# Pairs of chunks in the edge stage of a two-layer graph network: one core, Trainium2

## The chip, the cores and the metric

The kernel runs on 1 core of one Trainium2 chip. The metric is the device time of one execution in microseconds (us), median of several. Before the change it is 840.73 us (three runs, 831.94 to 841.73).

## What is computed

Two message-passing layers over 625 nodes and 10000 edges, sorted by destination. Layer 0 is a transformer layer: per-edge attention logits from q[src] and k[dst], a softmax per destination, a sum of v[src], an output projection and an MLP. Layer 1, which the change touches, is cut here to its core (C = F = 128):

```python
xs = x[:, :C] @ W_in2f_s;  xv = einsum('nci,cf->nfi', x[:, C:], W_in2f_v)
sj, vj = xs[idx_j], xv[idx_j]                    # rows of the source node, 4 x 128 numbers
u = r_ij / norm(r_ij);  Yv = Y1_SCALE * u        # unit vector of the edge
W = (h @ Wf2 + bf2) * rcut_ij[:, None]           # the edge's filters, 4 x 128 of them used
m_s = [sj * Y0, (vj . Yv) / sqrt(3)] * W[:, :2F]         # scalar messages
m_v = [sj * Yv, vj * Y0] * W[:, 2F:4F]                   # vector messages, 3 components each
agg = segment_sum(concatenate(m_s, m_v), idx_i)          # sum per destination node
```

The sums then go through two small products and an activation, and are added to the layer's input.

## The kernel before

The edges of layer 1 lie in slots, sorted so that each chunk of 128 slots has destinations in only one of five tiles of 128 nodes. There are CH = 84 chunks. A chunk has two inputs: 259 KB of slot rows from `slots_dram` (a key, the source's index, the unit vector, 4 x 128 filters; ring of WR = 32 buffers, loaded by SyncE), and the source nodes' rows from `x_table`, 256 KB, gathered by GpSimd's indirect DMA into `xg` (ring of XR = 6). In the program's names BIG, HN, H, WO and WP are tensors in which slot rows lie, ARENA holds `xg`, the messages `M` and kept vectors, and O holds one-hot matrices.

The **first pass** goes over the chunks one at a time. For chunk c:

- GpSimd waits for the slot rows, copies the key into `keys` (L630), waits until the buffer of chunk c - 6 has been read (`read_done`) and issues the gather (L633).
- ScalarE makes the first of the three terms of the dot product (L815, `dot_first`), one chunk ahead, and three products of the scalar message with the unit vector (L823).
- VectorE multiplies filters and scalars into `M` (L1257), adds the second and third dot term (L1260, L1265), builds the one-hot matrix of destinations (L1237), and multiplies the last two message parts (L1269). Between L1260 and L1265 it makes, for the chunk before, the two vector parts that the second pass needs (L1246, `keep_vectors`); that is the last reader of the gathered rows and what raises `read_done`.
- TensorE sums with the one-hot matrix as weights: 4 x 128 columns (L1576) as soon as `tu_done` and `oh3_done` allow, then 2 x 128 columns (L1579) after `m_done`. It raises `agg1_mm`, which frees the ring of three message buffers.

Gathered rows count as landed by pairs of chunks, since two gathers share one semaphore: both must be there before the even one starts.

```python
def x_landed(c):
    return S(f"x_in{c % XR // 2}"), 32 * (c // XR + 1)
# GpSimd, chunk c
    if c >= XR:
        pool.wait_ge(S("read_done"), c - XR + 1)
```

The **second pass** builds each chunk's one-hot matrix again from `keys` (VectorE, L1237) and sums the kept vectors with it (TensorE, L1589). The order on each engine is that of the written code; engines meet through semaphores only.

## Time and profile before

| what | value |
|---|---|
| median of the runs | 840.73 us |
| the profiled execution, its time and its span | 840.38 us, 838.6 us |
| busy in the span: TensorE, VectorE, GpSimd, ScalarE | 83%, 68%, 61%, 37% |
| first pass of layer 1, first VectorE to last TensorE instruction | 615.69 to 770.80 us |
| second pass, TensorE | some 774 to 812 us |
| granted TensorE clock, mean | 0.965 of full |

PE is TensorE, PEld its weight load, DVE VectorE, ACT ScalarE, POOL GpSimd, SP SyncE. The first pass is some 155 us of the 838.6, a stretch with limits of its own, so the shares of the whole span say little about it; the views used below are cut to it. The profiled execution is within 0.4 us of the median, so a sum made against it carries over.

### The profile page before, as it was taken

Reading aid. Unit: us, or ns where it says so; the run is one execution under the profiler, and the core shown is the slowest. Engines: PE = TensorE matmul, PEld = TensorE weight load, DVE = VectorE, ACT = ScalarE, POOL = GpSimd, SP = SyncE. Lnnn points to the kernel's source line nnn. Section 1 sums busy time; section 2 is a strip of 40 time slices with the busy share of each in tenths; the row PEclk is TensorE's granted clock in tenths of the full one; section 3 lists DMA queues with packets and bytes.
Section 4 is the critical chain, followed back from the end, with each engine's and each line's share of the span. In section 5 each row is a group of like instructions: output and inputs, shape, how many; then the busy total and the mean of one; then the engine's idle time right before and its main releaser. Section 6 shows DMA issues by size and latency. Waiting matters only on the chain.

```text
span 838.6 us, 9947 instructions
## 1 busy us (share of the span) xinstructions
PE 693.2 (83%) x2801; PEld 400.9 (48%) x2807; DVE 574.0 (68%) x1549; ACT 309.4 (37%) x705; POOL 513.0 (61%) x561
## 2 busy tenths in 40 slices
PE   0099769889999859999879999989647887888996
PEld 0066434356556435555436775444323333434885
DVE  7932651678888588897588243544269999998864
ACT  0021753677777610000142111000046666775021
POOL 6877776677777657777477664732078678663000
PEclk9999989999999979999997999999879999999999
DMA  8310794665557989766779998974968988542001
GB/s 267 106 5 4 243 307 111 224 180 167 180 167 223 367 290 389 204 178 186 198 229 277 248 276 244 236 213 112 381 207 285 293 294 279 182 139 63 1 1 62
DMA packets 88056, 168.06 MB, mean 200 GB/s; under 512 B 26301, under 2 KB 30215, under 8 KB 86753
## 3 DMA queue, kind: packets, MB, share of 16 engines
q1 hardware_dynamic: 46736, 96.65, 33.5%
q0 software_dynamic: 37616, 68.90, 31.4%
q10 hardware_dynamic: 3650, 1.87, 0.8%
q8 instruction: 25, 0.41, 0.2%
q14 instruction: 29, 0.23, 0.1%
HBM read 106.63 MB, written 60.56 MB: 199 GB/s over the span
## 4 chain that ended last, share of the span: by engine, by line
PE 41%; DVE 19%; DMA 18%; POOL 9%; ACT 6%; issue 4%; SPq 2%; ACTq 0%; POOLq 0%; DVEq 0%
PE PS L1488 8%; PE PS L1342 5%; PE PS L1373 4%; PE PS L1546 4%; POOL ARENA L633 4%; PE PS L1589 4%; DMA SLOTS<-w_table 4%; PE PS L1398 2%; DVE ARENA L1269 2%; DMA slots_dram<-ARENA,pos 2%; PE PS L1339 2%; DVE ARENA L1257 2%; DMA ARENA<-x_table,BIG 2%; SPq L510 2%; DMA WP<-w_table 2%
## 5 line engine op out<-in xcount | busy, mean ns | idle before, releaser
L1576 PE MATMUL PS<-ARENA,O 128*128 128x512 f32 x168 | 93.9, 642 | 40.3 <-ACT ARENA L823 35.2
L585 POOL DMA_INDIRECT slots_dram<-BIG,pos x80 | 97.0, 1213 | 33.0 <-issue 28.2
L597 POOL DMA_INDIRECT logit<-s_table,gidx x88 | 84.2, 957 | 30.9 <-issue 26.5
L1488 PE MATMUL PS<-ARENA,O 128*128 128x512 f32 x176 | 96.3, 640 | 2.0 <-DVE ARENA L1158 1.9
L1342 PE MATMUL PS<-wf,WO 128*125 128x512 f32 x160 | 81.8, 614 | 8.7 <-ACT BIG L699 4.1
L1524 PE MATMUL PS<-BIG 128*128 128x320 f32 x256 | 72.2, 446 | 1.6 <-ACT BIG L780 1.6
L1546 PE MATMUL PS<-BIG,ARENA 128*128 128x512 f32 x160 | 72.0, 605 | 0.9 <-ACT ARENA L789 0.9
L1087 DVE TENSOR_REDUCE MAXIMA<-PS 128x8 f32<-128x1024 f32 x44 | 53.8, 1222 | 24.4 <-PE PS L1424 24.3
L633 POOL DMA_INDIRECT ARENA<-x_table,BIG x49 | 56.3, 1148 | 18.8 <-DVE BIG L1246 8.7
L1524 PEld LDWEIGHTS PS<-BIG 128*128 128x128 f32 x256 | 50.3, 197 | 23.4 <-issue 2.2
L618 POOL DMA_INDIRECT ARENA<-v_table,gidx x48 | 50.0, 1041 | 14.6 <-issue 11.3
L1576 PEld LDWEIGHTS PS<-ARENA,O 128*128 128x128 f32 x168 | 27.2, 192 | 65.0 <-issue 63.3
L1490 PEld LDWEIGHTS PS<-logit,O 128*128 128x128 f32 x176 | 33.6, 191 | 42.5 <-issue 42.5
L1579 PEld LDWEIGHTS PS<-ARENA,O 128*128 128x128 f32 x168 | 32.7, 194 | 41.6 <-issue 41.6
L1579 PE MATMUL PS<-ARENA,O 128*128 128x256 f32 x168 | 50.9, 385 | 0.0
L823 ACT ACTIVATE ARENA<-ARENA,BIG 128x128 f32<-128x128 f32 x147 | 47.7, 388 | 1.4 <-DVE ARENA L1257 1.3
L1546 PEld LDWEIGHTS PS<-BIG,ARENA 128*128 128x128 f32 x160 | 30.3, 194 | 36.5 <-issue 35.1
L777 ACT ACTIVATE BIG<-PS 128x512 f32<-128x512 f32 x5 | 2.9, 601 | 110.0 <-PE PS L1510 110.0
L1342 PEld LDWEIGHTS PS<-wf,WO 128*125 128x125 f32 x160 | 25.3, 187 | 26.8 <-ACT BIG L699 8.1
L1373 PE MATMUL PS<-BIG 128*128 128x320 f32 x128 | 36.5, 448 | 1.0 <-ACT BIG L669 1.0
L1421 PE MATMUL PS<-ARENA,ident_b 128*128 128x512 bf16 x88 | 33.4, 379 | 3.5 <-ACT ARENA L747 3.5
L1424 PEld LDWEIGHTS PS<-ARENA,pick 128*128 128x128 bf16 x352 | 27.0, 98 | 16.1 <-issue 5.6
(335 smaller groups left out, 1558.5 us busy)
## 6 DMA issues: line engine op xcount, KB each, us to landing
BIG<-slots_dram SPq DMA_DIRECT2D x49, 259.0 KB, 4.7
w_table<-WP SPq DMA_DIRECT2D x41, 256.0 KB
w_table<-BIG SPq DMA_DIRECT2D x39, 256.0 KB
BIG<-in_L_gnn_W_dram SPq DMA_DIRECT2D x16, 256.0 KB
ARENA<-w_table SPq DMA_DIRECT2D x16, 256.0 KB, 6.7
s_table<-ARENA SPq DMA_DIRECT2D x3, 1280.0 KB, 9.5
WP<-w_table SPq DMA_DIRECT2D x15, 256.0 KB, 7.7
s_table<-ARENA SPq DMA_DIRECT2D x3, 1220.0 KB, 9.5
```

Source lines behind the costliest of these rows:

```text
L585: pool.indirect_dma_start(out=slots_dram[0][:, :], out_offset=bass.IndirectOffsetOnAxis(ap=pos[:, 0, c:c + 1], axis=0), in_=pack[0][:, c, ...
L597: pool.indirect_dma_start(out=logit[:, c, :], out_offset=None, in_=s_table[:, :], in_offset=bass.IndirectOffsetOnAxis(ap=gidx[:, 2, c:c + ...
L618: pool.indirect_dma_start(out=v_buf(c), out_offset=None, in_=v_table[:, :], in_offset=bass.IndirectOffsetOnAxis(ap=gidx[:, 0, c:c + 1], ax ...
L633: pool.indirect_dma_start(out=xg[:, c % XR, :, :].rearrange("p j f -> p (j f)"), out_offset=None, in_=x_table[:, :], in_offset=bass.Indire ...
L1087: dve.tensor_reduce(out=cmax[:, :, c], in_=pair(2 * (c % 2)).rearrange("p (h n) -> p h n", h=H), axis=X_AXIS, op=ALU.max).then_inc(S("max_ ...
L1342: ins = pe.matmul(bank[0:EP, :], hid[g % 2][:, j * EP:(j + 1) * EP], wf2[:, :], start=True, stop=True)
L1373: ins = pe.matmul(PS[:, QK_BANKS[n % 3] + a, 0:NH], wqkv[:, k, b * P:(b + 1) * P], ht[:, k, a * NH:(a + 1) * NH], start=(k == 0), stop=(k ...
L1488: pe.matmul(PS[:, ds(tile, 1), :].rearrange("p a n -> p (a n)"), O[:, m, :], msgs[:, m, :], start=False, stop=False)
L1524: ins = pe.matmul(PS[:, 4 + 2 * (f % 2) + a, 0:NH], w1[:, k, f * P:(f + 1) * P], ht[:, k, a * NH:(a + 1) * NH], start=(k == 0), stop=(k == ...
L1546: ins = pe.matmul(PS[:, t, :], gelu_t[:, f, t * P:(t + 1) * P], w2[:, f, :], start=(f == 0), stop=(f == FT - 1))
L1576: pe.matmul(scatter_bank(tile), O[:, c % 4, :], M[:, c % 3, 0:4, :].rearrange("p m f -> p (m f)"), start=False, stop=False)
L1579: pe.matmul(scatter_half(tile), O[:, c % 4, :], M[:, c % 3, 4:6, :].rearrange("p m f -> p (m f)"), start=False, stop=False).then_inc(S("ag ...
```

## The change

The first pass takes two chunks at a time, pair q = (2q, 2q + 1):

- the three products of VectorE (L1257, L1246, L1269) become one instruction each for both chunks, of twice the columns; the dot terms stay one instruction a chunk;
- the one-hot matrices of a pair are one `tensor_tensor` compare of `iota_n` with `keys`; `keys` is now the slot key minus the slot's local index, made by one GpSimd `tensor_tensor` a pair instead of two copies, and VectorE waits for it (`keyed`);
- ScalarE makes both first dot terms, then six products;
- there are three pairs of message buffers instead of three buffers; TensorE does both chunks' 512-column products, then both 256-column ones;
- `read_done` rises once a pair, and GpSimd waits for it once a pair and then issues two gathers. XR stays 6, so the ring of gathered rows is three pairs. SyncE's ring of slot rows stays 32 chunks, waited for once a pair.

The second pass makes its one-hot matrices by pairs too.

```diff
-        M = carve(3 * 7 * C).rearrange("p (w m f) -> p w m f", w=3, m=7)
+        M = carve(6 * 7 * C).rearrange("p (w m f) -> p w m f", w=6, m=7)
...
# SyncE
-                if c >= WR:
-                    sp.wait_ge(S("read_done"), c - WR + 1)
-                    sp.wait_ge(S("agg1_mm"), c - WR + 1)
-                    sp.wait_ge(S("keyed"), c - WR + 1)
+                if c >= WR and c % 2 == 0:
+                    sp.wait_ge(S("read_done"), (c - WR) // 2 + 1)
+                    sp.wait_ge(S("agg1_mm"), c - WR + 2)
+                    sp.wait_ge(S("keyed"), (c - WR) // 2 + 1)
...
# GpSimd
-                pool.wait_ge(*w_landed(c))
-                pool.tensor_copy(out=keys[:, c:c + 1], in_=w_buf(c)[:, 0:1]).then_inc(S("keyed"), 1)
-                if c >= XR:
-                    pool.wait_ge(S("read_done"), c - XR + 1)
+                if c % 2 == 0:
+                    pool.wait_ge(*w_landed(c + 1))
+                    pool.tensor_tensor(out=keys[:, c:c + 2], in0=w_pair(c // 2)[:, :, 0], in1=local[:, 1, c:c + 2],
+                                       op=ALU.subtract).then_inc(S("keyed"), 1)
+                    if c >= XR:
+                        pool.wait_ge(S("read_done"), (c - XR) // 2 + 1)
...
# ScalarE
-            def dot_first(c):
+            def dots_first(q):
...
+                act.wait_ge(*x_landed(2 * q + 1))
+                if q >= 3:
+                    act.wait_ge(S("agg1_mm"), 2 * (q - 2))
+                for z in range(2):
+                    ins = act.activation(m_pair(q)[:, z, 4, :], x_pair(q)[:, z, 1, :], ACT.Copy, scale=unit(2 * q + z, 0))
+                ins.then_inc(S("dot_a"), 1)
...
+            for q in range(CH // 2):
+                if q + 1 < CH // 2:
+                    dots_first(q + 1)
+                act.wait_ge(S("t_done"), q + 1)
+                for z in range(2):
+                    for i in range(3):
+                        ins = act.activation(m_pair(q)[:, z, 1 + i, :], m_pair(q)[:, z, 6, :], ACT.Copy, scale=unit(2 * q + z, i))
+                    ins.then_inc(S("tu_done"), 1)
...
# VectorE
-                dve.tensor_scalar(O[:, c % 4, :], iota_n[:, :], local[:, 1, c:c + 1], key, ALU.add, ALU.is_equal).then_inc(S("oh3_done"), 1)
+            def pair_hots(q):
...
+                dve.tensor_tensor(out=O[:, 2 * (q % 2):2 * (q % 2) + 2, :],
+                                  in0=iota_n[:, :].unsqueeze(1).to_broadcast([P, 2, P]),
+                                  in1=keys[:, 2 * q:2 * q + 2].unsqueeze(2).to_broadcast([P, 2, P]),
+                                  op=ALU.is_equal).then_inc(S("oh3_done"), 1)
...
+            for q in range(CH // 2):
+                W, x, m = filters(q), x_pair(q), m_pair(q)
+                dve.wait_ge(*x_landed(2 * q + 1))
+                if q >= 3:
+                    dve.wait_ge(S("agg1_mm"), 2 * (q - 2))
+                dve.tensor_tensor(out=m[:, :, 0:7:6, :], in0=W[:, :, 0, :, :], in1=x[:, :, 0:1, :].to_broadcast([P, 2, 2, C]),
+                                  op=ALU.mult).then_inc(S("t_done"), 1)
+                dve.wait_ge(S("dot_a"), q + 1)
+                for z in range(2):
+                    dve.scalar_tensor_tensor(out=m[:, z, 4, :], in0=x[:, z, 2, :], scalar=unit(2 * q + z, 1), in1=m[:, z, 4, :],
+                                             op0=ALU.mult, op1=ALU.add).then_inc(S("dot"), 1)
+                if q:
+                    keep_vectors(q - 1)
+                dve.wait_ge(S("dot"), 4 * q + 2)
...
+                dve.wait_ge(S("keyed"), q + 1)
+                if q >= 2:
+                    dve.wait_ge(S("agg1_mm"), 2 * (q - 1))
+                pair_hots(q)
+                dve.wait_ge(S("dot"), 4 * q + 4)
+                dve.tensor_tensor(out=m[:, :, 4:6, :], in0=W[:, :, 1, :, :], in1=x[:, :, 0:2, :], op=ALU.mult
+                                  ).then_inc(S("m_done"), 1)
...
# TensorE
+                pe.wait_ge(S("oh3_done"), q + 1)
+                for z in range(2):
+                    pe.wait_ge(S("tu_done"), 2 * q + z + 1)
+                    pe.matmul(scatter_bank(tiles[z]), O[:, 2 * (q % 2) + z, :], m_pair(q)[:, z, 0:4, :].rearrange("p m f -> p (m f)"),
+                              start=False, stop=False)
+                pe.wait_ge(S("m_done"), q + 1)
+                for z in range(2):
+                    pe.matmul(scatter_half(tiles[z]), O[:, 2 * (q % 2) + z, :], m_pair(q)[:, z, 4:6, :].rearrange("p m f -> p (m f)"),
+                              start=False, stop=False).then_inc(S("agg1_mm"), 1)
```

VectorE, in the middle of the first pass, before: one chunk is six instructions (of two chunks here, from the first product of the one to the last of the other).

```order
L1257 TENSOR_TENSOR ARENA<-WO,ARENA 128x2x128 [waits x_in0]
L1260 SCALAR_TENSOR_TENSOR ARENA<-ARENA,WO 128x128 [waits dot_a]
L1246 TENSOR_TENSOR BIG<-ARENA,WO 128x256 [waits m_done]
L1265 SCALAR_TENSOR_TENSOR ARENA<-ARENA,WO 128x128 [waits dot]
L1237 TENSOR_SCALAR O<-iota_n,local,WO 128x128
L1269 TENSOR_TENSOR ARENA<-WO,ARENA 128x256 [waits dot]
L1257 TENSOR_TENSOR ARENA<-WO,ARENA 128x2x128 [waits x_in1]
```

The same place after; L1273 is the first product, L1277 and L1283 the dot terms, L1265 now `keep_vectors`, L1257 now the one-hot pair, L1290 the last product.

```order
L1273 TENSOR_TENSOR ARENA<-HN,ARENA 128x2x2x128 [waits x_in1]
L1277 SCALAR_TENSOR_TENSOR ARENA<-ARENA,HN 128x128 [waits dot_a]
L1277 SCALAR_TENSOR_TENSOR ARENA<-ARENA,HN 128x128
L1265 TENSOR_TENSOR BIG<-ARENA,WO 128x512 [waits m_done]
L1283 SCALAR_TENSOR_TENSOR ARENA<-ARENA,HN 128x128 [waits dot]
L1283 SCALAR_TENSOR_TENSOR ARENA<-ARENA,HN 128x128
L1257 TENSOR_TENSOR O<-iota_n,keys 128x256 [waits keyed]
L1290 TENSOR_TENSOR ARENA<-HN,ARENA 128x2x256 [waits dot]
```

Twelve instructions for two chunks became eight; `keep_vectors` of the pair before is the fourth of them.

GpSimd, in the middle of the first pass, before: each gather has its own wait for a free buffer.

```order
L630 COPY keys<-BIG 128x1 [waits w_in2]
L633 DMA ARENA<-x_table,BIG 128x512 [waits read_done]
L630 COPY keys<-BIG 128x1 [waits w_in2]
L633 DMA ARENA<-x_table,BIG 128x512 [waits read_done]
L630 COPY keys<-BIG 128x1 [waits w_in2]
```

The same place after.

```order
L646 TENSOR_TENSOR keys<-BIG,local 128x2 [waits w_in2]
L650 DMA ARENA<-x_table,BIG 128x512 [waits read_done]
L650 DMA ARENA<-x_table,BIG 128x512
L646 TENSOR_TENSOR keys<-BIG,local 128x2 [waits w_in2]
L650 DMA ARENA<-x_table,BIG 128x512 [waits read_done]
```

The odd chunk's gather now stands behind the even one's in the same release, and both behind one wait.

## Rows read from the trace of the kernel before

**Rows 1.** Stretches: length, busy us (instructions) of each engine, granted clock, DMA share, GB/s.

```profile
core 0: us, PE busy (x) PEld busy (x) DVE busy (x) ACT busy (x) POOL busy (x), PEclk, DMA share, GB/s
332.00:350.00 18.00, 18.00 (x69) 10.02 (x67) 14.92 (x34) 0.00 (x0) 13.90 (x14) 1.00 0.78 244
...
620.00:700.00 80.00, 63.67 (x177) 30.91 (x176) 79.41 (x264) 54.44 (x176) 62.67 (x89) 1.00 0.89 288
720.00:750.00 30.00, 26.10 (x69) 11.49 (x68) 30.00 (x102) 23.38 (x69) 20.80 (x34) 1.00 0.50 149
...
430.00:440.00 10.00, 4.96 (x17) 2.25 (x16) 9.07 (x23) 3.60 (x10) 8.17 (x7) 0.97 0.79 200
440.00:449.00 9.00, 6.70 (x15) 4.30 (x16) 8.82 (x17) 2.79 (x5) 6.71 (x5) 0.50 0.98 280
```

**Rows 2.** Groups, 640 to 740 us: busy, mean ns | idle before, and its releasers.

```profile
L1576 PE MATMUL PS<-ARENA,O 128*128 128x512 f32 x110 | 61.2, 639 | 18.0 <-ACT ARENA L823 15.8 <-DVE O L1237 2.2
...
L1257 DVE TENSOR_TENSOR ARENA<-BIG,ARENA 128x256 f32<-128x256 f32 x37 | 15.3, 414 | 1.2 <-DMA ARENA<-x_table,BIG 0.9 <-PE PS L1579 0.3
L815 ACT ACTIVATE ARENA<-ARENA,BIG 128x128 f32<-128x128 f32 x37 | 14.7, 397 | 20.8 <-DMA ARENA<-x_table,BIG 14.2 <-PE PS L1579 5.1 <-DMA ARENA<-x_table,WP 1.5
```

**Rows 3.** Timeline of VectorE, one chunk: start, duration, instruction.

```profile
679.64 0.41 DVE L1257 TENSOR_TENSOR ARENA<-HN,ARENA 128x256 f32<-128x256 f32 x1
679.98 0.34 DVE L1260 SCALAR_TENSOR_TENSOR ARENA<-ARENA,HN 128x128 f32<-128x128 f32 x1
680.24 0.41 DVE L1246 TENSOR_TENSOR ARENA<-ARENA,WO 128x256 f32<-128x256 f32 x1
680.58 0.34 DVE L1265 SCALAR_TENSOR_TENSOR ARENA<-ARENA,HN 128x128 f32<-128x128 f32 x1
...
681.44 0.41 DVE L1257 TENSOR_TENSOR ARENA<-HN,ARENA 128x256 f32<-128x256 f32 x1
```

**Rows 4.** The same operation with 512 columns, in layer 0 (groups, whole span).

```profile
L1158 DVE TENSOR_TENSOR ARENA<-ARENA,logit 128x512 f32<-128x512 f32 x48 | 32.9, 686 | 2.1 <-DMA ARENA<-v_table,gidx 2.1
```

**Rows 5.** Timelines: gathers of chunks 40 and 41, ScalarE's wait, VectorE's start on 40.

```profile
680.92 0.98 POOL L633 DMA_INDIRECT ARENA<-x_table,H  x1 [0.56 <-DVE ARENA L1246]
...
682.72 0.97 POOL L633 DMA_INDIRECT ARENA<-x_table,H  x1 [0.57 <-DVE ARENA L1246]
...
687.69 0.40 ACT L815 ACTIVATE ARENA<-ARENA,H 128x128 f32<-128x128 f32 x1 [1.22 <-DMA ARENA<-x_table,H]
...
688.62 0.41 DVE L1257 TENSOR_TENSOR ARENA<-H,ARENA 128x256 f32<-128x256 f32 x1
```

**Rows 6.** Gathers, median us to landing: 640:700, 718:750, 332:350, 309:331.

```profile
ARENA<-x_table,BIG POOLq DMA_INDIRECT x22, 4.9
...
ARENA<-x_table,BIG POOLq DMA_INDIRECT x6, 3.4
...
ARENA<-v_table,gidx POOLq DMA_INDIRECT x8, 3.8
...
ARENA<-v_table,gidx POOLq DMA_INDIRECT x12, 7.0
```

**Rows 7.** Timeline of GpSimd: indirect DMAs one behind the other.

```profile
302.60 0.99 POOL L613 DMA_INDIRECT slots_dram<-WP,pad_pos  x1 [0.30 <-issue]
303.89 0.96 POOL L613 DMA_INDIRECT slots_dram<-WP,pad_pos  x1 [0.30 <-issue]
```

**Rows 8.** Timelines: the pass's first and last ScalarE work, and its last TensorE work.

```profile
615.69 0.69 ACT L815 ACTIVATE ARENA<-ARENA,WO 128x128 f32<-128x128 f32 x2 [15.78 <-DMA ARENA<-x_table,WO]
...
766.72 1.91 ACT L823 ACTIVATE ARENA<-ARENA,BIG 128x128 f32<-128x128 f32 x6
...
769.35 1.02 PE L1576 MATMUL PS<-ARENA,O 128*128 128x512 f32 x2
...
770.21 0.59 PE L1579 MATMUL PS<-ARENA,O 128*128 128x256 f32 x2
```

**Rows 9.** The chain that ended last, between the two passes.

```profile
773.26 1.02 DVE O L1237 x4
```

More of the change, by code:

```diff
@@ L234, in gnn_two_layer_kernel @@
         assert H * PAIRS <= SW
-        kept += [MAXIMA[:, n * 2 * C:(n + 1) * 2 * C] for n in range(2 * SW // (2 * C))]
+        kept_pairs = [home[:, n * 4 * C:(n + 1) * 4 * C].rearrange("p (z i f) -> p z i f", z=2, i=2) for home in
+                      (PART2, ARENA[:, AGG_END:], MAXIMA[:, :], SLOTS[:, :], brow[:, :]) for n in range(home.shape[1] // (4 * C))]
         def homes(*places):
@@ L265, in gnn_two_layer_kernel @@
         w2sv = sb("w2sv", [P, 2, C])
-        w_homes = [home[:, n * SW:(n + 1) * SW] for home in
-                   (WO[:, :, :].rearrange("p k n -> p (k n)"), HN, H0, BIG[:, 0:KT * NP + FT * D])
-                   for n in range(home.shape[1] // SW)]
-        assert len(w_homes) >= WR - 1 and CH % XR == 0
-        w_homes += [WP[:, n * SW:(n + 1) * SW] for n in range(3)]
-        assert len(w_homes) >= WR and WR % 8 == 0 and CH - WR <= len(kept)
+        w_pairs = [home[:, 2 * n * SW:2 * (n + 1) * SW].rearrange("p (z w) -> p z w", z=2) for home in
+                   (WO[:, :, :].rearrange("p k n -> p (k n)"), HN, H0, BIG[:, 0:KT * NP + FT * D], WP)
+                   for n in range(home.shape[1] // (2 * SW))]
+        assert len(w_pairs) >= WR // 2 and WR % 8 == 0 and XR % 2 == 0 and CH % XR == 0 and (CH - WR) // 2 <= len(kept_pairs)
         PS = ctx.enter_context(nc.psum_tensor("PS", [P, 8, 512], F32))
@@ L401, in x_landed, with w_pair, filters, vectors_kept @@
             return S(f"x_in{c % XR // 2}"), 32 * (c // XR + 1)
-        def vector_kept(c):
-            return (kept[c] if c + WR < CH else w_part(c)[:, 0:2 * C]).rearrange("p (i f) -> p i f", i=2)
+        def w_pair(q):
+            return w_pairs[q % (WR // 2)]
+        def filters(q):
+            return w_pair(q)[:, :, W1:SW].rearrange("p z (b f a) -> p z a b f", b=2, a=2)
+        def vectors_kept(q):
+            if 2 * q + WR < CH:
+                return kept_pairs[q]
+            return w_pair(q)[:, :, W1:W1 + 2 * C].rearrange("p z (i f) -> p z i f", i=2)
+        def m_pair(q):
+            return M[:, 2 * (q % 3):2 * (q % 3) + 2, :, :]
+        def x_pair(q):
+            return xg[:, 2 * q % XR:2 * q % XR + 2, :, :]
         def quad_jobs(k, half):
@@ L1272, in _ @@
+            keep_vectors(CH // 2 - 1)
             dve.wait_ge(S("agg1_closed"), 1)
@@ L1274, in _ @@
                             ).then_inc(S("agg1_half"), 1)
-            dve.wait_ge(S("keyed"), CH)
-            for c in range(4):
-                one_hot(c, keys[:, c:c + 1])
+            for q in range(2):
+                pair_hots(q)
             for t in range(0, NT, 2):
@@ L1280, in _ @@
                                 ).then_inc(S("agg_sb"), 1)
-            for c in range(4, CH):
-                dve.wait_ge(S("agg2_mm"), c - 3)
-                one_hot(c, keys[:, c:c + 1])
+            for q in range(2, CH // 2):
+                dve.wait_ge(S("agg2_mm"), 2 * (q - 1))
+                pair_hots(q)
             dve.wait_ge(S("agg1_closed"), 2)
```

78 lines of the change are left out of this document (18 added, 60 removed).

## The prediction

> **What bounds the kernel now.** I read the page's list of groups first, for where the first pass of layer 1 lies (615.7 to 770.8 us), and then only views cut to it. The table of stretches [rows 1] shows VectorE busy for 79.4 of 80 us and later for 30.0 of 30, TensorE for about 80 and 87% of the same time, and the DMA engines at a share of 0.89 up to about 710 us, while slot rows are still loaded, and of 0.50 behind it. The groups [rows 2] say who waits: TensorE for ScalarE's products, ScalarE 14 us for gathered rows, VectorE next to nothing, 1.2 us in 100. So VectorE sets the pace. One chunk is 1.80 us, from product to product (679.64 to 681.44) [rows 3]; a pair is 3.60.
>
> How far off the next limit is can be seen for chunks 40 and 41 [rows 5]. The second gather is issued at 682.72, ScalarE, which waits for it, goes on at 687.69, 4.97 us later, and VectorE starts chunk 40 at 688.62. The rows came 0.9 us before they were needed. That margin is what the argument turns on.
>
> **VectorE's work.** The spacings are what counts, since the end of one instruction overlaps the next [rows 3]: 0.34 us behind a 256-column product, 0.26 behind a 128-column dot term; the other three of the chunk share the remaining 0.86, again 0.26, 0.26 and 0.34. A product of 512 columns lasts 0.686 us against 0.412 [rows 3, 4], 0.27 more, so its spacing is 0.61. A pair after the change is three of these (1.83), four dot terms (1.04) and one compare of 256 columns (0.34, taken as a product of that size; 0.26 would be half its columns at the old form's rate, and 0.41 the full duration): 3.21 us against 3.60. That is 0.39 a pair, 16.4 us over 42 pairs, if nothing else comes to bound it. TensorE does not: a chunk is 0.86 us for the wide product (769.35 to 770.21) and 0.43 for the narrow one, half of the 0.86 as it has half the columns [rows 8], 2.58 a pair. ScalarE does not: two first dot terms 0.69 and six products 1.91 [rows 8], 2.6 a pair. The new order on TensorE moves work between instants at which it is idle; cost nothing, cover its idle 1.0 us a pair.
>
> **The gathers.** This is the part that gets dearer. The ring of gathered rows stays six chunks, now three pairs, and a buffer is given back only when `keep_vectors` has read both of its chunks, one iteration later. Follow one release in steady state, from the start of iteration q - 2:
>
> - the first product, then two dot terms. They need ScalarE's two terms, 0.69 [rows 8], which start at the same landing as VectorE does when rows are late, so 0.70 instead of 0.61; plus 2 x 0.26 makes 1.22.
> - `keep_vectors` of pair q - 3 with 512 columns, 0.69: 1.91.
> - GpSimd's start behind it. Now the product at 680.24 ends at 680.65 and the gather starts at 680.92 [rows 3, 5], 0.27: 2.18.
> - the even chunk's gather, and behind it the odd one's. Indirect DMAs one behind the other start 1.29 us apart [rows 7]. I take 1.28: 3.46.
> - from issue to landing of the odd one, call it L. Then iteration q can start.
>
> So two iterations last at least 3.46 + L, and VectorE's 3.21 a pair is reached only with L below 2.96 us. Medians of L in this trace [rows 6]: 4.9 with slot rows being loaded, 3.4 without, 3.8 for layer 0's gathers of the same size issued back to back at a DMA share of 0.78 [rows 1], and 7.0 where the DMA engines are full. Before the change the same loop had room: even and odd gathers are released one at a time, five and four chunks ahead, so that 4 x 1.80 = 7.2 us stand against some 1.1 (to the end of L1246) + 0.3 + L, and the 0.9 us of margin above is what is left.
>
> Loaded part: 1040 KB a pair took a share of 0.89 at 3.60 us a pair; at about 3.9 the share is 0.82, a little above the 0.78 at which L was 3.8 and below the 0.89 at which it was 4.9. I take 4.4 (an estimate between these two rows, nearest the middle since two slot loads now start together), bounds 3.9 and 4.9. That makes 7.86 for two pairs, 3.93 a pair, 0.33 more than now. Unloaded part: L = 3.4, bounds 3.3 and 3.8: 6.86, 3.43 a pair, 0.17 less than now.
>
> **The other edits.** The wait for `keyed` is met: GpSimd makes the keys of pair q before it waits for the buffer of that pair. VectorE's new wait for TensorE ahead of the one-hot pair: TensorE can begin pair n when ScalarE is done with it, and ScalarE, in program order, first waits for the rows of pair n + 1. So from the start of iteration n + 1: 0.69, six products to about 2.6, then the second wide and two narrow products, 4.3 at the latest; the one-hot pair that needs this stands 2.1 us into iteration n + 2, at 5.5 or later. It costs nothing as long as a pair lasts over 2.2 us. Message buffers of three pairs are free even earlier. SyncE asks for slot rows two chunks at a time, 16 pairs ahead, so they are not late. In the second pass four one-hot instructions stand on the chain between the passes, 1.02 us [rows 9], and two of 0.34 take their place: 0.3 us saved; the rest of that pass is TensorE's and stays.
>
> One rule of the Trainium skill is held against this. "DMA: Bandwidth & Descriptors", section "Anatomy of one DMA — SWDGE (gpsimd) path", gives about 2.0 us plus bytes over 436 GB/s for a DMA issued by GpSimd, which for a 256 KB gather is an estimate of 2.6 us; with that as L the change would be bound by VectorE, the first rival below. The trace differs: 3.4 to 4.9 us, and the measurement decides.
>
> **The sum.** Against the profiled execution, 840.38 us. Pair 0 starts at 615.69 [rows 8] as now. Pair 1 at 619.0 and pair 2 at 622.3, whose gathers need no release. Pair 3 needs pair 0's buffers: 619.0 + 3.46 + 4.4 = 626.9. Then two pairs at a time: slot rows are still loaded up to about pair 27 (chunks 0 to 51, pairs 0 to 25, each free a buffer for one of the last 52 loads), 12 x 7.86 = 94.3, pair 27 at 721.2. Seven times 6.86 = 48.0 more: pair 41 at 769.2. Its end is longer than now, as ScalarE has 0.69 for its dot terms, the six products of pair 40 and six of its own (1.9 each) before TensorE's last 1.7: 6.1 us, so the pass ends at 775.3 instead of 770.8 (770.21 + 0.59) [rows 8]. That is 4.5 us more, less 0.3 from the second pass: 844.6, and with the 0.35 us between this execution and the median, 845 us. With the low bounds of L the pass ends at 768.1 (837), with the high ones at 784.6 (854).
>
> **Rivals.**
> - **VectorE stays the bound; gathers are hidden.** For it: ScalarE's waits for gathers are not VectorE's today, and rows arrive in time. Against it: L would have to be below 2.96, and no row of rows 6 is. Pair 41 would start at 615.8 + 41 x 3.21 = 747.4, the end 5.4 later at 752.8: 840.4 - 18.0 - 0.3 = 822 us.
> - **The transfers released together collide.** Two slot loads and two gathers, 1040 KB, are now set free within about a pair. If the odd gather sees the full DMA engines, L is nearer to the 7.0 of the full stretch than to 4.4; with 6.0 a loaded pair is 4.73 us, and the pass ends at about 796: 865 us. It becomes over 2% slower from an L of about 5.4 on. Against it: the mean share falls, and the back-to-back gathers at 0.78 showed 3.8.
> - **TensorE's clock falls.** It stood at the higher level (1.00) with TensorE busy 80% [rows 1]; it was 0.97 while TensorE was busy for 5.0 of 10 us and 0.50, the lower level, in the 9 us behind. At 2.58 of 3.93 us it would be busy 66%, between these. At the lower level a pair takes 5.16 us of TensorE, 1.2 over the loop; over 2% slower would need ten or more pairs of this on top of the forecast, some 50 us of low clock: about 860 us.
> - That the change does not do what it says is excluded by the order above.
>
> **How the numbers follow.** Forecast (gather loop, 836 to 854): 0.67. VectorE bound, 822: 0.12. Collision, 865: 0.12. Clock, about 860: 0.09. Two per cent, which is also what a measurement of this kernel can tell from none, is 16.8 us: 824 to 857.5. Faster by over 2%: most of the first rival, 0.10. Slower by over 2%: the other two, 0.19. The range reaches from the forecast's low bound halfway to the first rival, and up to the clock's: 827 to 861.
>
> **What would show it.** In the changed kernel's profile: VectorE's pair of about 3.2 us of work, with idle time in front of the first product (L1273) released by the gathers' DMA in most pairs, which is now 1.2 us in 100; a pair every 3.9 us before about 720 us and every 3.4 behind; ScalarE's first dot terms waiting for the same landings; GpSimd's second gather 1.3 us behind the first; a DMA share near 0.82. I would be wrong if L in back-to-back pairs is under 3, if the gathers' starts come earlier than `keep_vectors` suggests, or if the compare costs more than 0.41.

## The result, and the profile after

The changed kernel takes 878.81 us (median of 10 runs, 864.11 to 884.68), the kernel before 840.34 us on the same chip (10 runs, 831.94 to 847.54). The ratio is 1.039, with a 95% interval of 1.032 to 1.046: slower by 4%. All ratios here compare only the fast executions of both kernels, leaving out those over 1.5% above the fastest, so this one is below the quotient of the two medians, 1.046. The forecast was 845 us with a range up to 861.

The profiled execution took 872.68 us, with a span of 870.9 against 838.6 before. The difference of 32.3 lies in the first pass of layer 1. Before, it ran from 615.69 to 770.80, 155.1 us. Now it runs from 613.87 to about 803.2, 189.3 us, which is 34.2 longer; the pass begins 1.8 us earlier, and what follows it takes 67.7 us as before (67.8). The first view is the table of stretches of the changed kernel, which answers to [rows 1]: length, busy us of TensorE, its weight loads, VectorE, ScalarE and GpSimd, the granted clock, the DMA share, GB/s.

```profile
620.00:700.00 80.00, 58.98 (x143) 30.51 (x142) 59.28 (x143) 43.62 (x144) 54.17 (x54) 0.86 0.70 228
...
620.00:780.00 160.00, 117.03 (x289) 60.04 (x288) 120.23 (x289) 87.74 (x289) 112.26 (x109) 0.88 0.65 205
```

VectorE, busy for 79.4 of 80 us before, now works 59.3 of them. No engine is full, and the DMA share fell from 0.89 to 0.70. So no engine is short of throughput; the pass waits on a loop. The groups of 640 to 740 us, which answer to [rows 2], name it (busy, mean ns | idle before, and its releasers):

```profile
L1598 PE MATMUL PS<-ARENA,O 128*128 128x512 f32 x91 | 53.2, 711 | 26.1 <-ACT ARENA L843 26.1
L833 ACT ACTIVATE ARENA<-ARENA,BIG 128x128 f32<-128x128 f32 x32 | 11.1, 394 | 32.7 <-DMA ARENA<-x_table,BIG 32.7
L1273 DVE TENSOR_TENSOR ARENA<-BIG,ARENA 128x512 f32<-128x512 f32 x16 | 11.1, 691 | 15.2 <-DMA ARENA<-x_table,BIG 15.2
```

VectorE's first product of a pair (L1273) and ScalarE's first dot terms (L833) wait for gathered rows, 15 and 33 us in this window alone, and TensorE waits behind ScalarE. This is the gather loop of the forecast. It is only longer than forecast, and GpSimd's timeline with VectorE's beside it, for one release of a buffer, says where (start us, us, engine, line, op):

```profile
721.07 0.69 DVE L1265 TENSOR_TENSOR brow<-ARENA,BIG 128x512 f32<-128x512 f32 x1
721.67 0.61 DVE L1283 SCALAR_TENSOR_TENSOR ARENA<-ARENA,BIG 128x128 f32<-128x128 f32 x2
722.20 0.42 DVE L1257 TENSOR_TENSOR O<-iota_n,keys 128x256 f32<-128x256 f32 x1
722.53 0.68 DVE L1290 TENSOR_TENSOR ARENA<-BIG,ARENA 128x512 f32<-128x512 f32 x1
723.89 0.69 DVE L1273 TENSOR_TENSOR ARENA<-BIG,ARENA 128x512 f32<-128x512 f32 x1 [0.68 <-DMA ARENA<-x_table,BIG]
...
722.02 2.03 POOL L650 DMA_INDIRECT ARENA<-x_table,BIG  x1 [1.48 <-DVE brow L1265]
724.36 1.04 POOL L650 DMA_INDIRECT ARENA<-x_table,BIG  x1 [0.30 <-issue]
```

`keep_vectors` (L1265) ends at 721.76 and GpSimd starts the even gather at 722.02, 0.26 later, as forecast (0.27). But that gather occupies GpSimd for 2.03 us, against 0.97 and 0.98 in [rows 5]. Its whole middle lies under the compare and the last product (L1257, L1290), two `tensor_tensor` instructions with no gap between them; the last one ends at 723.21, and the gather is done 0.84 us behind that. Where the next pair's product follows without a gap as well, it lasts longer still:

```profile
743.48 0.61 DVE L1283 SCALAR_TENSOR_TENSOR ARENA<-ARENA,BIG 128x128 f32<-128x128 f32 x2
744.00 0.42 DVE L1257 TENSOR_TENSOR O<-iota_n,keys 128x256 f32<-128x256 f32 x1
744.34 0.68 DVE L1290 TENSOR_TENSOR ARENA<-BIG,ARENA 128x512 f32<-128x512 f32 x1
744.94 0.68 DVE L1273 TENSOR_TENSOR ARENA<-BIG,ARENA 128x512 f32<-128x512 f32 x1
745.54 0.61 DVE L1277 SCALAR_TENSOR_TENSOR ARENA<-ARENA,BIG 128x128 f32<-128x128 f32 x2
...
743.83 2.63 POOL L650 DMA_INDIRECT ARENA<-x_table,WP  x1 [1.48 <-DVE BIG L1265]
746.77 1.07 POOL L650 DMA_INDIRECT ARENA<-x_table,WP  x1 [0.30 <-issue]
```

Three `tensor_tensor` in a row, 744.00 to 745.6, and the gather ends at 746.46, 0.92 behind the start of the next dot term (L1277). By GpSimd's timeline, of the 39 even gathers that wait for a release 15 took 0.96 to 1.16 us, 15 took 1.65 to 2.03, and 9 took 2.63; the forecast had 0.98 for each. In 22 of the 24 long ones the compare starts 0.17 or 0.18 us into the gather; the other two began 0.02 and 0.21 us behind its start and took 1.84 and 1.65. No gather of this length stood in the trace before. The summaries of the gathers by source show it (those with rows in BIG, both gathers of a pair; min, median, max ns), of the changed kernel:

```profile
L650 POOL DMA_INDIRECT ARENA<-x_table,BIG x50: 942/1066/2634, 627.5 to 790.1; - x50
```

and of the kernel before:

```profile
L633 POOL DMA_INDIRECT ARENA<-x_table,BIG x49: 969/1012/1528, 628.1 to 760.7; - x49
```

The rest of the loop came out near the forecast. L, from a gather's issue to its landing, has a median of 4.6 us in 640 to 700 us and 3.6 in 750 to 780, by the DMA issues (both gathers of a pair, those of the largest group). The line for 640 to 700 us:

```profile
ARENA<-x_table,BIG POOLq DMA_INDIRECT x15, 4.6
```

Two smaller things. The waits from 620 to 795 us (total, times, longest) show what VectorE waits for other than rows:

```profile
DVE O L1257 <- PE PS L1602: 4.3, 5, 1.8
DVE O L1257 <- POOL keys L646: 2.4, 3, 0.8
```

And the last pair, which starts at 794.36, meets TensorE at its lower level, granted 0.53 of the higher, in the 3.6 us behind an idle time of 2.22:

```profile
796.00:799.60 3.60, 3.42 (x4) 1.51 (x5) 2.46 (x6) 2.56 (x9) 0.00 (x0) 0.53 0.00 0
799.60:803.20 3.60, 3.60 (x13) 2.29 (x13) 0.00 (x0) 0.00 (x0) 0.00 (x0) 1.00 0.02 5
```

Four wide products take 3.59 us there and 1.88 at the higher level, 1.7 of the 2.7 us by which this last pair is longer than the 6.1 forecast.

### The profile page after: what moved, and what is told of

The parts are those of the page before. It is cut to its first block, busy times and chain, and to the rows that moved or that the text cites. A ratio compares the mean times of both kernels' runs of the same rounds, so it can differ in the third digit from the quotient of the medians.

```text
span 870.9 us, 9583 instructions
## 1 busy us (share of the span) xinstructions
PE 702.3 (81%) x2801; PEld 406.9 (47%) x2807; DVE 551.6 (63%) x1339; ACT 304.6 (35%) x705; POOL 525.6 (60%) x519
## 4 chain that ended last, share of the span: by engine, by line
PE 42%; DMA 19%; DVE 12%; POOL 9%; ACT 7%; SPq 6%; issue 5%; POOLq 0%; ACTq 0%; DVEq 0%
PE PS L1509 8%; PE PS L1567 6%; SPq L525 6%; POOL ARENA L650 6%; PE PS L1363 5%; DMA ARENA<-x_table,BIG 5%; PE PS L1612 4%; PE PS L1394 4%; DMA slots_dram<-ARENA,pos 3%; PE PS L1419 2%; PE PS L1360 2%; DMA ARENA<-w_table 2%; PE PS L1445 1%; PE PS L1442 1%; DVE ARENA L1277 1%
## 5 line engine op out<-in xcount | busy, mean ns | idle before, releaser
L1598 PE MATMUL PS<-ARENA,O 128*128 128x512 f32 x168 | 98.7, 718 | 61.3 <-ACT ARENA L843 61.2
L1509 PE MATMUL PS<-ARENA,O 128*128 128x512 f32 x176 | 97.2, 645 | 1.2 <-DVE ARENA L1178 1.1
L650 POOL DMA_INDIRECT ARENA<-x_table,BIG x50 | 68.5, 1369 | 31.4 <-DVE BIG L1265 13.0
L1598 PEld LDWEIGHTS PS<-ARENA,O 128*128 128x128 f32 x168 | 34.4, 221 | 100.1 <-issue 98.6
L1545 PE MATMUL PS<-BIG 128*128 128x320 f32 x256 | 70.9, 441 | 1.6 <-ACT BIG L797 1.6
L1257 DVE TENSOR_TENSOR O<-iota_n,keys 128x256 f32<-128x256 f32 x84 | 35.3, 421 | 24.1 <-PE PS L1612 17.3
L1602 PEld LDWEIGHTS PS<-ARENA,O 128*128 128x128 f32 x168 | 35.9, 214 | 28.5 <-issue 25.6
L1602 PE MATMUL PS<-ARENA,O 128*128 128x256 f32 x168 | 47.3, 408 | 0.0
L1394 PE MATMUL PS<-BIG 128*128 128x320 f32 x128 | 35.0, 434 | 1.2 <-ACT BIG L686 1.2
```

What stands on the lines that cost most here:

```text
L650: pool.indirect_dma_start(out=xg[:, c % XR, :, :].rearrange("p j f -> p (j f)"), out_offset=None, in_=x_table[:, :], in_offset=bass.Indire ...
L1394: ins = pe.matmul(PS[:, QK_BANKS[n % 3] + a, 0:NH], wqkv[:, k, b * P:(b + 1) * P], ht[:, k, a * NH:(a + 1) * NH], start=(k == 0), stop=(k ...
L1509: pe.matmul(PS[:, ds(tile, 1), :].rearrange("p a n -> p (a n)"), O[:, m, :], msgs[:, m, :], start=False, stop=False)
L1545: ins = pe.matmul(PS[:, 4 + 2 * (f % 2) + a, 0:NH], w1[:, k, f * P:(f + 1) * P], ht[:, k, a * NH:(a + 1) * NH], start=(k == 0), stop=(k == ...
L1598: pe.matmul(scatter_bank(tiles[z]), O[:, 2 * (q % 2) + z, :], m_pair(q)[:, z, 0:4, :].rearrange("p m f -> p (m f)"), start=False, stop=False)
L1602: pe.matmul(scatter_half(tiles[z]), O[:, 2 * (q % 2) + z, :], m_pair(q)[:, z, 4:6, :].rearrange("p m f -> p (m f)"), start=False, stop=Fal ...
```

## The experiments

Theory A: while VectorE runs `tensor_tensor` instructions back to back, GpSimd's indirect DMA makes no progress, so the even gather lasts 2.0 or 2.6 us, and through the loop the pass gets longer. Its rivals blame TensorE (its new order, its clock), the transfers, or only the late release of the ring. In the expectations A is this theory; what the other names mean stands in each text. Each ratio is to the kernel before, run on the same chip.

### One-hot pair by `tensor_scalar`

```diff
+            def single_hots(q):
+                for z in range(2):
+                    ins = dve.tensor_scalar(O[:, 2 * (q % 2) + z, :], iota_n[:, :],
+                                            keys[:, 2 * q + z:2 * q + z + 1], None, ALU.is_equal)
+                ins.then_inc(S("oh3_done"), 1)
...
-                pair_hots(q)
+                single_hots(q)
```

> The changed kernel, with one edit undone in kind: in the first pass the two one-hot matrices of a pair are again two tensor_scalar instructions of 128 columns (key against iota), not one tensor_tensor. Theory A (GpSimd's indirect DMA makes no progress while VectorE runs tensor_tensor instructions back to back, and gets in at a tensor_scalar, a dot term or idle time): the even chunk's gather falls from 2.0 or 2.6 us to about 1.0, the odd one starts 1.3 us behind it instead of 2.05 on average, a pair goes from 4.45 to about 3.9 us, and the time from 879 to 848 to 856. Rival B (the gather is long because two are released together or because their rings are busy, whatever VectorE runs): gathers stay at 2.0 to 2.6 us, and the time stays at 876 to 884, VectorE having 0.2 us more a pair.

854.18 us, ratio 1.022 (1.014 to 1.030), against 1.039 for the changed kernel. The timeline, VectorE and GpSimd:

```profile
722.24 0.61 DVE L1289 SCALAR_TENSOR_TENSOR ARENA<-ARENA,BIG 128x128 f32<-128x128 f32 x2
722.77 0.47 DVE L1258 TENSOR_SCALAR O<-iota_n,keys 128x128 f32<-128x128 f32 x2
723.16 0.68 DVE L1296 TENSOR_TENSOR ARENA<-BIG,ARENA 128x512 f32<-128x512 f32 x1
...
722.60 1.09 POOL L650 DMA_INDIRECT ARENA<-x_table,BIG  x1 [1.48 <-DVE brow L1271]
723.99 0.95 POOL L650 DMA_INDIRECT ARENA<-x_table,BIG  x1 [0.30 <-issue]
```

The gather starts at the same place of the pair and lasts 1.09 us; from the even to the odd one it is 1.39 on average. Of the gathers that wait for a release none takes over 1.35; one before them, at 617.60, took 2.18 under the last and the first product. A pair fell from 4.56 to 4.10 us (loaded, from the start of pair 2 to that of pair 26) and from 4.33 to 3.71 (unloaded, pairs 26 to 41); the same ranges hold below. From the odd gather's issue to its landing it was 4.45 and 3.82 us on average, against 4.37 and 3.78 in the changed kernel: this did not get shorter, which speaks against the transfers. By the ratios a little under half of the slowdown is gone (1.022 against 1.039).

### The kernel before, with its one-hot by `tensor_tensor`

```diff
-                pool.tensor_copy(out=keys[:, c:c + 1], in_=w_buf(c)[:, 0:1]).then_inc(S("keyed"), 1)
+                pool.tensor_tensor(out=keys[:, c:c + 1], in0=w_buf(c)[:, 0:1], in1=local[:, 1, c:c + 1], op=ALU.subtract).then_inc(S("keyed"), 1)
...
-                dve.tensor_scalar(O[:, c % 4, :], iota_n[:, :], local[:, 1, c:c + 1], key, ALU.add, ALU.is_equal)
+                dve.wait_ge(S("keyed"), c + 1)
+                dve.tensor_tensor(out=O[:, c % 4, :], in0=iota_n[:, :],
+                                  in1=keys[:, c:c + 1].to_broadcast([P, P]), op=ALU.is_equal)
```

> The kernel before, with one part of the change alone: each chunk's one-hot matrix in the first pass is a tensor_tensor compare of iota with a key that GpSimd has made (key minus local index); chunks, rings, orders as before. Theory A: behind each keep_vectors the compare, the last product and the next chunk's first product are three tensor_tensor in a row, so a gather takes about 1.8 us instead of 0.98; with its key and gaps GpSimd needs about 2.3 us a chunk, more than VectorE's 1.80, and becomes the bound: 860 to 880 us. Rival B: gathers stay at 0.98 us and the time at 840 (835 to 845).

837.13 us, ratio 0.999 (0.995 to 1.003). Five of the 84 gathers lengthened to 1.70 or 1.71 us. One of them in the timeline:

```profile
680.65 0.28 DVE L1242 TENSOR_TENSOR O<-iota_n,keys 128x128 f32<-128x128 f32 x1
...
680.73 1.71 POOL L633 DMA_INDIRECT ARENA<-x_table,H  x1 [0.23 <-DVE ARENA L1252]
```

The median of the largest group went from 1.01 to 1.25. The time did not move, so A's expectation of the time failed, and so did the 1.8 us that it expected of each gather: others began at the same place, 0.08 us behind the start of the compare with both products behind it, and took 1.03. That the time stayed has a reason in the loop: here gathers are released four and five chunks ahead, GpSimd (70.5 of 80 us busy, by the table of stretches) just kept up, and the new compare takes 0.20 us of VectorE in place of 0.26. A longer gather costs only where a short loop runs through it.

### A ring of eight chunks under the changed kernel

```diff
-    XR = 6
+    XR = 8
...
+        SPARE = sb("SPARE", [P, 4 * C])
```

> The changed kernel with a ring of four pairs of gathered rows instead of three (two more homes for kept vectors make room). By the loop of the prediction three pairs, not two, then stand against keep_vectors to landing: (1.9 + 0.3 + 2.1 + 4.5) / 3 = 2.9 us a pair, under VectorE's 3.3. Theory A: VectorE now hardly idles, so the blocks of tensor_tensor stay, GpSimd has two gathers and a key a pair at 2.6 + 0.3 + 1.1 + 0.5 at worst and about 3.5 on average: 835 to 845 us. Rival B (only the ring counts, the gathers' length is latency like any other): a pair is 3.3 us, 826 to 834. If the ring is not what holds the change back: 870 or more.

835.53 us, ratio 0.996 (0.991 to 1.000): a pair fell to 3.80 and 3.29 us. Up to pair 29 some gathers are still as long as in the changed kernel, up to 2.63 us; they are off the loop.

```profile
L651 POOL DMA_INDIRECT ARENA<-x_table,BIG x50: 942/1082/2634, 622.3 to 752.1; - x50
```

This shows that the loop through the release is what made the changed kernel slower; the time is at the lower end of A's range and 1.5 us above B's, and does not tell these two apart. It also shows a limit of A. From pair 31 on all eleven even gathers took 1.09 or 1.10 us, though three `tensor_tensor` follow without a gap, in the order and at the distances that went with 2.63 us above:

```profile
744.38 0.41 DVE L1258 TENSOR_TENSOR O<-iota_n,keys 128x256 f32<-128x256 f32 x1
744.71 0.68 DVE L1291 TENSOR_TENSOR ARENA<-H,ARENA 128x512 f32<-128x512 f32 x1
745.32 0.68 DVE L1274 TENSOR_TENSOR ARENA<-BIG,ARENA 128x512 f32<-128x512 f32 x1
...
744.20 1.09 POOL L651 DMA_INDIRECT ARENA<-x_table,BIG  x1 [0.23 <-DVE H L1266]
```

### TensorE chunk by chunk

```diff
                 for z in range(2):
                     pe.wait_ge(S("tu_done"), 2 * q + z + 1)
                     pe.matmul(scatter_bank(tiles[z]), ...)
-                pe.wait_ge(S("m_done"), q + 1)
-                for z in range(2):
+                    pe.wait_ge(S("m_done"), q + 1)
                     pe.matmul(scatter_half(...)
```

> The changed kernel with TensorE's order undone: for each chunk of a pair the 512-column product and behind it the 256-column one, the second chunk's wide product behind the first chunk's narrow one. Theories A and B: TensorE waits for ScalarE in any case and the ring of three message pairs has room, so nothing changes, 873 to 884 us. Rival C (the order, through the bursts it makes and the lower clock, is what costs): back by 10 us or more, 868 or less.

877.01 us, ratio 1.044 (1.035 to 1.054), which the changed kernel's interval overlaps. An effect of TensorE's order does not stand out of the noise, and the 10 us or more of rival C are not there.

### Buffers released at once: `keep_vectors` behind the pair's own last product

```diff
-                if q:
-                    keep_vectors(q - 1)
                 dve.wait_ge(S("dot"), 4 * q + 2)
...
                                   ).then_inc(S("m_done"), 1)
+                keep_vectors(q)
```

> The changed kernel with keep_vectors of a pair directly behind that pair's last product, instead of in the next iteration; all else, the tensor_tensor compare too, as changed. The buffers are released about 1.6 us plus VectorE's wait for rows earlier, at about 3.5 us into the pair's own iteration; from there 0.3 + 1.3 to 2.0 + 4.4 to the landing, against three pairs. Theory A (the gather loop with its blocked first gather is the bound): the loop gives (3.5 + 0.3 + 1.7 + 4.4) / 3 = 3.3 us a pair, VectorE itself 3.4, so 828 to 838 us. If something other than the loop (TensorE's clock, the compare, the message ring) holds the changed kernel back: 860 or more.

834.82 us, ratio 0.995 (0.991 to 1.000). With the ring of six, the release one iteration earlier is worth as much as two more chunks of ring. Most of the even gathers take 1.17 us here and none over 1.39; they now start under VectorE's first product with a dot term close behind. So this run opens the loop in two ways, by the earlier release and by the shorter gather. The edit has a price: `keep_vectors` now waits for the product just ahead of it and the second dot terms for the first, some 0.12 us each by VectorE's timeline, which makes a full pair 3.44 us.

### `tensor_scalar` again, but behind the last product

```diff
-                single_hots(q)
                 dve.wait_ge(S("dot"), 4 * q + 4)
                 dve.tensor_tensor(out=m[:, :, 4:6, :], ...).then_inc(S("m_done"), 1)
+                single_hots(q)
```

> The kernel with two tensor_scalars a pair (854 us), its instructions all the same but the two tensor_scalars moved behind the pair's last product: behind keep_vectors then stand two dot terms, the 512-column product, the tensor_scalars. Theory A (a tensor_tensor in front of it keeps the gather out, a tensor_scalar or idle time lets it in): the even gather goes from 1.1 to about 1.7 us, a pair from 3.95 to 4.25 us, and the time to 862 to 872. Rival D (what mattered in that kernel was one tensor_tensor fewer, or a shorter VectorE pair, not what stands directly behind the release): nothing changes, 850 to 858.

858.34 us, ratio 1.026 (1.018 to 1.034): at the edge of the 850 to 858 of the other theory, not A's 862 to 872. The even gather stayed at 1.09 us though it meets a `tensor_tensor` of 512 columns:

```profile
715.49 0.60 DVE L1289 SCALAR_TENSOR_TENSOR ARENA<-ARENA,BIG 128x128 f32<-128x128 f32 x2
716.23 0.69 DVE L1295 TENSOR_TENSOR ARENA<-BIG,ARENA 128x512 f32<-128x512 f32 x1
716.84 0.47 DVE L1258 TENSOR_SCALAR O<-iota_n,keys 128x128 f32<-128x128 f32 x2
...
715.84 1.09 POOL L650 DMA_INDIRECT ARENA<-x_table,BIG  x1 [0.83 <-DVE brow L1271]
```

The product now waits for the dot terms: it starts at 716.23, and the terms ended at 716.09. The compare used to cover that wait. So A had to be narrowed: a small gap, here 0.14 us, is enough to let the gather in, and it is kept out only by instructions without a gap between them. Another reading fits this run as well: with the gap the product starts 0.39 us into the gather, and in the changed kernel the long gathers had their first `tensor_tensor` at 0.18 us or sooner.

### The changed kernel's own instructions, compare and last product swapped

```diff
-                pair_hots(q)
                 dve.wait_ge(S("dot"), 4 * q + 4)
                 dve.tensor_tensor(out=m[:, :, 4:6, :], ...).then_inc(S("m_done"), 1)
+                pair_hots(q)
```

> The changed kernel, instructions all the same (tensor_tensor compare, ring of three pairs), with the compare moved behind the pair's last product. That product waits for the dot terms, so behind keep_vectors' two dot terms VectorE has a gap of some 0.2 us before it, as the kernel with the tensor_scalars behind the product showed, where the gather took 1.09 us though a tensor_tensor of 512 columns followed the gap. Theory A as it now stands (a gather is kept out as long as tensor_tensor instructions follow without a gap, and any gap, dot term or tensor_scalar lets it in): the even gather takes 1.1 us instead of 2.0 or 2.6, and the time falls from 879 to 850 to 862. Rival E (tensor_tensor as the form of the compare is what keeps it out, by its broadcast operands or its reads of the keys that GpSimd has written): gathers stay at 2.0 us and more in most pairs, and the time at 870 or more.

853.49 us, ratio 1.023 (1.016 to 1.030), below the whole interval of the changed kernel. Not one instruction was changed, only an order, and a wait of VectorE was uncovered:

```profile
718.02 0.61 DVE L1283 SCALAR_TENSOR_TENSOR ARENA<-ARENA,BIG 128x128 f32<-128x128 f32 x2
718.76 0.69 DVE L1289 TENSOR_TENSOR ARENA<-BIG,ARENA 128x512 f32<-128x512 f32 x1
719.37 0.42 DVE L1257 TENSOR_TENSOR O<-iota_n,keys 128x256 f32<-128x256 f32 x1
...
718.38 1.09 POOL L650 DMA_INDIRECT ARENA<-x_table,BIG  x1 [2.77 <-DVE brow L1265]
719.77 1.44 POOL L650 DMA_INDIRECT ARENA<-x_table,BIG  x1 [0.30 <-issue]
```

Every even gather took 0.97 to 1.10 us, and none of any kind over 1.46. A pair is 4.13 and 3.76 us. This tells the narrowed theory from "a `tensor_tensor` compare is dearer than a `tensor_scalar` one", and from a cost of the compare's form in general (rival E). It does not tell the gap from the later start of the product, 0.38 us into the gather.

### Combinations

Ring of eight with the `tensor_scalar` pair, twice, on two chips:

> The changed kernel with four pairs of gathered rows and the one-hot matrices by tensor_scalar. Theory A: GpSimd is let in at the tensor_scalars, its gathers are 1.1 us, and VectorE's own work of 3.3 to 3.4 us a pair is the bound: 830 to 838 us, and GpSimd's busy time in the pass falls by 10% or more against the four pairs alone. Rival B: as with four pairs alone plus VectorE's 0.05 us a pair for the dearer compare, 836 to 840.

> The kernel with four pairs and tensor_scalar compares once more (828.5 us, ratio 0.991), on the same chip and beside the kernel before with a ring of eight. If pairs save VectorE's time and the ring only lets them: 826 to 832 us, ratio 0.985 to 0.995, below the kernel before with a ring of eight. If the ring alone is worth it: the two are the same.

828.53 us, ratio 0.991 (0.987 to 0.996), and 824.24 us, ratio 0.982 (0.977 to 0.988); both are a little faster than expected. In the first a pair takes 3.51 and 3.25 us, and VectorE is full again (30.00 of 30 us). GpSimd's busy time in 620 to 780 us fell from 114.2 us to 104.5, by 8.5%, not quite the 10% of A. Two gathers still took 2.31 and 2.92 us, at 679.11 and 681.72. The second stretch:

```profile
720.00:750.00 30.00, 26.32 (x75) 13.24 (x75) 30.00 (x83) 22.82 (x76) 23.17 (x26) 1.00 0.56 160
```

Ring of eight with `keep_vectors` behind the pair's own product, and ring of eight with the compare behind the last product:

> The changed kernel with both cures: four pairs of gathered rows, and keep_vectors directly behind the pair's last product. Theory A: neither the ring nor the release bounds; VectorE's 3.3 to 3.4 us a pair does, or GpSimd, kept out by tensor_tensors that now follow without idle time. 822 to 834 us, not below the 822 of the forecast's first rival. Rival B: the same, so this run does not tell them apart; it is the candidate for the fastest version.

> Four pairs of gathered rows and the compare (tensor_tensor) behind the pair's last product. Theory A: the 0.2 us gap in front of the product lets a gather in once a pair, so GpSimd keeps up; VectorE's pair is 3.2 us of work plus 0.2 of the gap: 826 to 836 us, close to the 828.5 of four pairs with tensor_scalars. Rival E: as four pairs alone plus the gap, 836 to 842.

832.29 us, ratio 0.995 (0.991 to 1.000), and 839.77 us, 0.994 (0.985 to 1.004): neither is clearly better than the ring alone. The second's interval is wide, and by its time it does not decide between A and E; its even gathers took 1.25 us at most, which is A's side. With the loop opened VectorE is nearly full (78.4 of 80 us in the first of the two), and a pair takes 3.44 and 3.45 us, which is VectorE's 3.2 us of work and the waits that are uncovered.

The kernel before with a ring of eight, so that the ring is not credited to the pairs:

> The kernel before, chunk by chunk, with a ring of eight gathered chunks instead of six; two homes of kept vectors moved, and after the first pass VectorE and ScalarE also wait for the last keep_vectors before they write over the rows. Its VectorE was busy throughout the pass, so more room in the ring should give nothing: 834 to 841 us, ratio within 0.5% of 1. If it is 830 or less, the ring and not the pairs is what makes the kernels with four pairs faster.

834.26 us, ratio 0.997 (0.994 to 1.000). The ring is worth at most 0.6% there. The best version, pairs with the ring of eight and `tensor_scalar`, took 824.24 us on the same chip, 1.2% under that, and the intervals of the two ratios do not meet.

## Why the prediction was wrong

**The step that failed** is the term "the even chunk's gather, and behind it the odd one's ... I take 1.28". It was taken from [rows 7], two indirect DMAs behind one another, without regard to what VectorE ran beside them, and used in a place where VectorE runs `tensor_tensor` instructions of 256 and 512 columns, with both inputs in SBUF, back to back beside the first. From the even to the odd gather it was 2.05 us on average in the loaded part (pairs 3 to 26) and 2.13 in the unloaded (27 to 41), by the timeline. The long gathers also made GpSimd late for the next release, so that the step before it, 0.27, became 0.53 and 0.71. Over half as many loops as pairs:

- gathers' spacing and start, loaded: (0.77 + 0.26) / 2 x 24 = 12.4 us
- the same, unloaded: (0.85 + 0.44) / 2 x 15 = 9.7
- L with the start behind it, 4.53 and 3.96 against 4.4 and 3.4: 1.6 and 4.2

That is 27.9 us; from the first pair's start to the last one's it was 180.5 us against 153.5 forecast, 27.0 more. The 22 us of the first two lines are the failed term. The runs bear this out: with `tensor_scalar` compares it was 160.7 us from the first pair's start to the last one's, and with compare and product swapped 161.9, so 19.8 and 18.6 of the 27.0 us came back with the gathers' length. The time is then 853 to 854 us, in the range and 9 over the forecast.

**Could it be seen before?** The trace of before held the sign. A gather that started under a `tensor_tensor` followed by another took 1.44 us where its fellows in [rows 5] took 0.97 and 0.98; GpSimd's and VectorE's timeline of before:

```profile
690.25 1.44 POOL L633 DMA_INDIRECT ARENA<-x_table,BIG  x1 [0.16 <-issue]
...
690.10 0.41 DVE L1269 TENSOR_TENSOR ARENA<-H,ARENA 128x256 f32<-128x256 f32 x1
690.43 0.41 DVE L1257 TENSOR_TENSOR ARENA<-H,ARENA 128x256 f32<-128x256 f32 x1
690.77 0.34 DVE L1260 SCALAR_TENSOR_TENSOR ARENA<-ARENA,H 128x128 f32<-128x128 f32 x1
```

The gathers of [rows 5] start at 680.92 and 682.72, while the one-hot `tensor_scalar` runs or right behind it. The change removed just that instruction from the place where its gathers start, and put a `tensor_tensor` there. And beside the DMAs of [rows 7] VectorE did run `tensor_tensor` instructions back to back, but of 160 and 64 columns and with one input in PSUM, and those held nothing; the DMA behind the two of [rows 7]:

```profile
305.16 0.96 POOL L613 DMA_INDIRECT slots_dram<-WP,pad_pos  x1 [0.30 <-issue]
...
305.30 0.32 DVE L1137 TENSOR_TENSOR logit<-logit,PS 128x160 f32<-128x160 f32 x1
305.54 0.47 DVE L1136 TENSOR_TENSOR logit<-logit,PS 128x64 f32<-128x64 f32 x2
```

So the operation was the same in name; its operands and its length were not.

**A rule on this.** The Trainium skill, "SBUF — State Buffer", section "Who interferes with whom", says that a VectorE `tensor_tensor` with both inputs in SBUF contends with GpSimd's reads, and infers that it does not stall the generation of DMA descriptors, while copies and `tensor_scalar` in their two-port modes do. The traces agree that the two contend and differ on the inference: a run of `tensor_tensor` held the indirect DMA at 2.03 and 2.63 us. On `tensor_scalar` they show both: with two of 128 columns in the compare's place it took 1.09, while one of 2560 columns at the kernel's start went with 2.51 us, where the three DMAs before it took 1.19 each:

```profile
31.99 1.49 DVE L976 TENSOR_SCALAR H<-H 128x2560 f32<-128x2560 f32 x1
...
32.04 2.51 POOL L585 DMA_INDIRECT slots_dram<-BIG,pos  x1 [0.30 <-issue]
```

**The other steps.**
- `keep_vectors` ends 1.93 and 1.90 us after the iteration's start (loaded and unloaded averages): 1.91 was forecast.
- The gather loop as the bound, with VectorE idle in front of L1273: right, and shown by the ring and by the early release, which both bring the time back to 835.
- L, from the odd gather's issue to its landing, on average: loaded 4.4 forecast, 4.37 measured. Unloaded 3.4 forecast from a kernel that issues one gather at a time, 3.78 measured, which was the high bound.
- VectorE's pair at 3.21 us: right. By the second timeline above the compare stands 0.34 before the product (744.00 to 744.34) and the product 0.60 before the next; 744.94 to 747.53 and 0.60 make 3.19. Where rows are late, the wait for ScalarE's first terms adds the 0.1 forecast; only, this work was not the bound.
- `keyed` wait "met": missed, 2.4 us in 3 places, as GpSimd is held up in the long gathers.
- The wait for TensorE ahead of the one-hot pair "costs nothing": missed by 4.3 us of waiting in five places, where TensorE is at its lower level.
- Second pass: the one-hot instructions on its chain went from 1.02 us [rows 9] to 0.67, the 0.3 forecast; the chain that ended last:

```profile
805.67 0.67 DVE O L1257 x2
```

**The rivals.** VectorE bound did not happen. The collision did not: L was 4.37 us in the loaded part. The clock did fall, to a mean of 0.86 over 620 to 700 us, but it came back to 0.97 over 620 to 780 us, from 0.88, when nothing but the order of two VectorE instructions was changed; the table of stretches of that kernel:

```profile
620.00:780.00 160.00, 120.99 (x332) 62.47 (x332) 135.26 (x315) 97.14 (x318) 92.31 (x113) 0.97 0.67 212
```

So the fall went with the waits. What it costs within the 32 us was not taken apart beyond the 1.7 us of the last pair and VectorE's 4.3 us of waiting. The true cause was none of the three.

**Open.** That the instructions beside the gather's start set its length is shown by the two runs that changed only these; the exact condition is not. In the changed kernel, of 31 even gathers that met a run of `tensor_tensor` without a gap at their start, 24 were held and 7 were not: pairs 10, 17 and 30 with the same order and distances as the held ones (1.09 to 1.10 us), and pairs 4, 12, 19 and 40, which began 0.10 to 0.19 us behind the compare (1.08 to 1.16). With a ring of eight eleven in a row were not held.

Two things in the timelines narrow it down. With the compare starting 0.17 or 0.18 us into the gather, all 18 gathers of the changed kernel for which GpSimd had been idle for over 1 us were held, and every one that got through, there and with the ring of eight, came 0.23 us behind GpSimd's own instruction for the keys, as some of the held ones did too. And with the ring of eight pairs 16, 23 and 27 have the compare 0.25 us into the gather, again without a gap, and took 0.97. So a gap may not be what lets a gather in; that the run begins too late to catch it fits as well, and no run here tells the two apart. One gather fits neither: the 2.92 us at 681.72, with ring of eight and `tensor_scalar`, met dot terms and `tensor_scalar` first and a `tensor_tensor` only 0.82 us on. [rows 7], with one input in PSUM, points to the reads of `tensor_tensor` as what keeps the DMA out, but those instructions are shorter too, so this is not shown.

## What to carry to other kernels

A duration holds for its neighbours: before a GpSimd DMA is moved, look at what VectorE runs in its new place, and price it from a row that has the same there. When buffers are given back in pairs, write down the loop from release to landing over the ring's depth; if VectorE's work per loop is less than that, one more pair of ring or an earlier release is what makes the batching pay. Merging instructions can cost more than it saves: here two `tensor_scalar` compares a pair, or one compare moved behind the product, gave 1.022 and 1.023 where the merged compare in the old place gave 1.039.

## What the runs showed of the hardware

- GpSimd's indirect DMA of 256 KB occupies it for 0.95 to 1.1 us when VectorE is idle, is in a `tensor_scalar` of 128 columns or at the start of a dot term (`scalar_tensor_tensor`, both inputs in SBUF); for 1.44 to 1.71 under two or three short `tensor_tensor`; for 2.03 under a compare of 256 and a product of 512 columns; for 2.63 when a further product follows. Where it is held, it ends 0.84 us behind the last of them (1.03 to 1.16 us in all where it is not, in the same places).
- VectorE is not slowed by a gather that is held (0.68 us for 512 columns beside 2.03 and 2.63). Where a gather of 0.96 us and a product started within 0.04 us of each other, the product took 0.77 (early release, 683.93).
- Merging two `tensor_tensor` of 256 columns into one of 512 saved 0.07 us of VectorE's time (spacings of 0.34 twice against 0.61).
- The odd gathers of pairs 27 to 41, with almost all slot rows loaded, landed 3.8 us after their issue on average, against a median of 3.4 for gathers issued one at a time.
